# Expert tiles in two lists: 24 of 72 run among the last attention steps, weights packed in DRAM

**Profile.** One profiled execution on the slowest core, in us unless ns is written; L12 is line 12 of the kernel. 1 busy time (PEld: TensorE's weight loads), 2 busy tenths in 40 slices (PEclk: granted clock), 3 DMA queues, 4 the chain that ended last, 5 costly groups with the idle time before them and its releaser, 6 DMA issues.

```text
span 646.2 us, 13332 instructions
## 1 busy us (share of the span) xinstructions
PE 510.6 (79%) x3738; PEld 419.3 (65%) x3739; DVE 455.3 (70%) x1447; ACT 331.2 (51%) x866; POOL 272.3 (42%) x274
## 2 busy tenths in 40 slices
PE   5668989899898899898899984442059999999950
PEld 4454858668487586685776763431059999999940
DVE  7425486685888888889898877556727677776736
ACT  4064764476384765656656635332126555555520
POOL 7401025223252155636527455645615445444540
PEclk9568998999899999899999976755559999999985
DMA  7910000000000000001001000100212222222219
GB/s 165 266 28 1 1 1 1 2 2 1 0 2 2 2 1 26 10 1 34 1 2 34 2 30 5 34 26 29 71 45 63 65 63 65 64 63 63 69 50 356
DMA packets 34576, 28.13 MB, mean 44 GB/s; under 512 B 6823, under 2 KB 30265, under 8 KB 34528
## 3 DMA queue, kind: packets, MB, share of 16 engines
q1 hardware_dynamic: 24288, 16.45, 9.2%
q0 software_dynamic: 4352, 8.47, 4.0%
q10 hardware_dynamic: 5888, 2.62, 1.4%
HBM read 16.36 MB, written 11.67 MB: 43 GB/s over the span
## 4 chain that ended last, share of the span: by engine, by line
PE 46%; DVE 25%; issue 8%; POOL 7%; DMA 6%; ACT 5%; SPq 1%; DVEq 1%; POOLq 0%; ACTq 0%
PE pO L1104 7%; PE pO L880 5%; PE pS L1091 4%; PE pS L859 4%; DVE cacc L1220 4%; PE pA L1091 3%; POOL expert_rows L1788 3%; DVE x_tok L1382 3%; PE pG L787 2%; PE pG L890 2%; DVE lc L1237 2%; DMA expert_out<-yT,vext 2%; DVE PT L1278 2%; PE pG L959 2%; DMA ktok<-expert_out 1%
## 5 line engine op out<-in xcount | busy, mean ns | idle before, releaser
L1788 POOL DMA_INDIRECT expert_rows<-xrow,slot x64 | 64.6, 1010 | 31.2 <-issue 16.8
L880 PEld LDWEIGHTS pO<-vext,PT 128*128 128x128 f32 x512 | 62.6, 195 | 4.9 <-DVE PT L1278 3.4
L880 PE MATMUL pO<-vext,PT 128*128 128x64 f32 x512 | 63.7, 274 | 2.0 <-DVE PT L1278 1.6
L1278 DVE TENSOR_TENSOR PT<-pS,D 128x512 f32<-128x512 f32 x64 | 42.8, 685 | 20.4 <-PE pS L859 20.4
L711 ACT ACTIVATE sz<-pA,b1f 128x128 f32<-128x128 f32 x144 | 41.2, 369 | 30.6 <-PE pA L1091 30.6
L711 ACT ACTIVATE sx<-pS,b1f 128x128 f32<-128x128 f32 x144 | 41.2, 369 | 29.4 <-PE pS L1091 29.4
L538 ACT ACTIVATE D<-pA 128x512 f32<-128x512 f32 x64 | 38.1, 595 | 32.4 <-DVE PT L1278 20.5
L1781 POOL TENSOR_TENSOR var<-var,mhalf 128x16 f32<-128x16 f32 x16 | 49.0, 3063 | 12.9 <-DVE var L1310 12.8
L1837 POOL DMA_INDIRECT expert_out<-yT,vext x36 | 35.2, 978 | 45.0 <-DVE yT L1634 44.7
L1761 POOL TENSOR_TENSOR vs<-vext,gtok 128x1056 f32<-128x1056 f32 x7 | 13.8, 1966 | 95.4 <-ACT gtok L530 62.2
L1837 POOL DMA_INDIRECT expert_out<-yT,vs x36 | 35.7, 992 | 39.8 <-DVE yT L1634 32.7
(11 more groups left out here) (325 smaller groups left out, 1352.1 us busy)
## 6 DMA issues: line engine op xcount, KB each, us to landing
vs<-expert_rows SPq DMA_DIRECT2D x36, 65.0 KB
vext<-expert_rows SPq DMA_DIRECT2D x36, 65.0 KB
x_tok<-in_x SPq DMA_DIRECT2D x8, 256.0 KB, 7.1
w<-in_L_ffn_W SPq DMA_DIRECT2D x1, 2048.0 KB, 10.6
w<-in_L_ffn_W SPq DMA_DIRECT2D x8, 256.0 KB, 6.4
xT<-expert_out SPq DMA_DIRECT2D x4, 512.0 KB, 5.0
out<-x_tok ACTq DMA_DIRECT2D x8, 256.0 KB, 6.3
expert_rows<-xrow,slot POOLq DMA_INDIRECT x64, 2.3
```

Source lines behind the costliest of these rows:

```text
L880: last = mm(pO[b // 2][:, o:o + OS], PT[:, h % 2, b, :], vext2[t % 2][:, w:w + OS], start=False, stop=(h % HPH == HPH - 1), skip_group_che ...
L1278: v.tensor_tensor(PT[:, h % 2].rearrange("p b i -> p (b i)"), pS[h % 2][:, :], D[:, h % 2].rearrange("p b i -> p (b i)"), ALU.mult).then_i ...
L1788: g.indirect_dma_start(xs, bass.IndirectOffsetOnAxis(slot[:, k, b:b + 1].bitcast(U32), 0), xrow[:, b, k, :], None).then_inc(sem(f"scattere ...
```

**Old kernel.**

| | before |
|---|---|
| time, median of 3 runs | 651.68 us (651.17 to 654.03) |
| the profiled execution: its time, its span | 647.97 us, 646.2 us |
| busy: TensorE, VectorE, ScalarE, GpSimd | 510.6, 455.3, 331.2, 272.3 us |

**Reference program.**

```python
x = x + mlstm_block(group_norm(x))              # block 1: gated linear attention, 8 heads
t = to_tokens(x)
t = t + causal_attention(layer_norm(t))         # block 2: over the 4 batch entries at each place
t = t + ffn(layer_norm(t))                      # block 3: top 2 of 8 experts

def ffn(x, Wr, br, ln_g, ln_b, W1, b1, W2, b2):
    probs = softmax(xt @ Wr + br)
    top_p, top_idx = top_k(probs, 2)
    weights = top_p / top_p.sum(axis=-1, keepdims=True)
    xn = (xt - mean) * rsqrt(var + 1e-5)
    xe = xn[None] * ln_g[:, None] + ln_b[:, None]
    h = gelu(einsum('end,edh->enh', xe, W1) + b1[:, None])     # 128 -> 512
    y = einsum('enh,ehd->end', h, W2) + b2[:, None]            # 512 -> 128
    out = (weights * y of the two chosen experts).sum()
```

**Modification.** The expert tiles are made in two lists. The first list is made during step 7, when the rows of four blocks (0 to 3) have been counted: 24 tiles, all full, go through in three rounds whose instructions are woven by hand among those of steps 8 to 11 on every engine. The second list holds what is left, 48 tiles, in a loop of 6 rounds after the last step. W1, the bias b1 and the norm's scale and shift of each expert are written once to DRAM side by side (128 x 518 floats an expert), and SyncE loads one expert's pack for each tile into one of four buffers; VectorE's copies of W1 and b1 go. One tile's hidden product now takes one PSUM bank with one signal for all four parts, instead of two halves with a signal each, and the turned rows move from the banks pG to pS. The buffers of the expert part lie in xT, which is free once step 7 has read it. Some operations inside a step also change places.

```diff
+EARLY = 4
+FIRST = 24
+EARLY_ROUNDS = FIRST // UNROLL
+PACK = F + FK + 2
...
+        pack = nc.dram_tensor("expert_pack", [E, P, PACK], F32).ap()
...
+        w1p = sb("w1p", [P, WBUFS, PACK])
+        small = sb("small", [P, E, FK + 2])
...
@@ sync
+            sp.dma_start(pack[:, :, 0:F], a["L1_ffn_W1"]).then_inc(sem("packed"), 16)
...
+                sp.dma_start(pack[:, :, F:].rearrange("e p c -> p e c"), small[:, :, :]).then_inc(sem("packed"), 16)
...
+            def rows(row, u):
+                sp.dma_start(xin[u // 4][:, u % 4], xs[bass.ds(row, ROWS), :].rearrange("(j p) c -> p j c", p=P)
+                             ).then_inc(sem(f"rows_loaded{u}"), 16)
+            def weights(e, u):
+                sp.dma_start(w1p[:, u % WBUFS, :], pack[bass.ds(e, 1)].rearrange("e p c -> p (e c)")
+                             ).then_inc(sem(f"weights_loaded{u}"), 16)
+            def feed(r, u, more):
+                i = UNROLL * r + u
+                e = expert_of(i)
+                more = more or u < UNROLL - 2
+                row = row_of(i + 2) if more else None
+                sp.wait_ge(sem("gelu_done"), i - WBUFS + 1)
+                weights(e, u)
+                if more:
+                    v = (u + 2) % UNROLL
+                    if not (isinstance(r, int) and r == 0 and u < 6):
+                        sp.wait_ge(sem(f"y_sent{v}"), 16 * SUBS * (r + (0 if u < 6 else 1)))
+                    rows(row, v)
+            sp.wait_ge(sem("packed"), 16 * 2)
+            sp.wait_ge(sem("list_made"), 1)
+            for u in range(WBUFS):
+                weights(expert_of(u), u)
+            for k in range(2):
+                for b in range(B):
+                    sp.wait_ge(sem(f"scattered{k}{b}"), 16 * EARLY)
+            filled(sp, T - 1, "z1")
+            for u in range(WBUFS + 2):
+                rows(row_of(u), u)
+            for i in range(WBUFS, FIRST):
+                feed(i // UNROLL, i % UNROLL, i < FIRST - 2)
...
@@ scalar (excerpt of the woven order)
+            attn_turned(T - 2)
+            route_exp(T - 4)
+            send_rows(T - 4)
+            gelu(0, 0)
+            gelu(0, 1)
+            gelu(0, 2)
+            gelu(0, 3)
+            route_rows(T - 3)
+            gelu(0, 4)
+            gelu(0, 5)
+            attn_tanh(T - 2)
+            rows_turned(T - 3)
+            gelu(0, 6)
+            attn_exp(T - 2)
+            gelu(0, 7)
...
@@ tensor
             def hidden(r, u):
                 i = UNROLL * r + u
                 pe.wait_ge(sem("inputs_ready"), i + 1)
+                pe.wait_ge(sem(f"weights_loaded{u}"), 16 * (r + 1))
...
                 for k in range(FK):
-                    bank = (pA, pS)[u % 2][k // 2]
-                    last = mm(bank[:, ROWS * (k % 2):ROWS * (k % 2 + 1)], w1f[u % WBUFS][:, P * k:P * k + P],
+                    last = mm(pA[u % 2][:, ROWS * k:ROWS * k + ROWS], w1p[:, u % WBUFS, P * k:P * k + P],
                               xeT[:, u % WBUFS, :], start=True, stop=True)
-                    if k % 2 == 1:
-                        last.then_inc(sem("hidden_ready"), 1)
+                last.then_inc(sem("hidden_ready"), 1)
...
@@ tensor (excerpt of the woven order)
+            attn_turn(T - 2)
+            turn_heads(T - 1, 0)
+            first0 = early(0)
+            turn_in(0, 0)
+            counts(T - 4)
+            turn_in(0, 1)
+            hidden(0, 0)
+            turn_in(0, 2)
+            turn_heads(T - 1, 1)
+            hidden(0, 1)
+            result(0, 0, first0 & (E - 1))
+            turn_in(0, 3)
+            hidden(0, 2)
+            result(0, 1, (first0 >> (EBITS * 1)) & (E - 1))
...
@@ vector
+            def first_list():
+                dve.wait_ge(sem("pool_tables_made"), 1)
+                taken(dve, EARLY - 1, "count")
+                chain(v.tensor_tensor(cnt[:, :], offs[0:1, :], region0[0:1, :], ALU.subtract))
+                chain(v.tensor_scalar(tls[:, :], cnt[:, :], 1.0 / ROWS, 0.5 / ROWS - 0.5, ALU.mult, ALU.add))
...
+                places_of(0, FIRST).then_inc(sem("list_made"), 1)
...
             def inputs(r, u):
                 i = UNROLL * r + u
                 dve.wait_ge(sem("rows_turned"), i + 1)
-                v.tensor_scalar(xeT[:, u % WBUFS, :], pG[u % 2][:, 0:ROWS], lngbT[:, bass.ds(e, 1)],
-                                lngbT[:, bass.ds(e + E, 1)], ALU.mult, ALU.add).then_inc(sem("rows_scaled"), 1)
-                v.tensor_copy(w1f[u % WBUFS][:, :], w1[:, bass.ds(e, 1), :].rearrange("p e f -> p (e f)")
-                              ).then_inc(sem("inputs_ready"), 1)
-                v.tensor_copy(b1f[:, u % WBUFS, :], b1T[:, :, bass.ds(e, 1)].rearrange("p k e -> p (k e)")
-                              ).then_inc(sem("bias1_ready"), 1)
+                dve.wait_ge(sem(f"weights_loaded{u}"), 16 * (r + 1))
+                w = w1p[:, u % WBUFS, :]
+                v.tensor_scalar(xeT[:, u % WBUFS, :], pS[u % 2][:, 0:ROWS], w[:, F + FK:F + FK + 1],
+                                w[:, F + FK + 1:F + FK + 2], ALU.mult, ALU.add).then_inc(sem("inputs_ready"), 1)
...
@@ gpsimd (excerpt of the woven order)
+            row_scale(T - 4)
+            head_rstd(T - 1, 1)
+            send(0, 0)
+            mix_rstd(T - 3)
+            send(0, 1)
+            send(0, 2)
+            scatter(T - 4, 0)
+            send(0, 3)
+            send(0, 4)
+            scatter(T - 4, 1)
```

More of the change, by code:

```diff
@@ L86, in __init__ @@
         names += [(n, 0) for n in ("uq0", "uq1", "gtok")]
[L87 to L91, removed]
+        for t in range(T - 1):
+            names += [(n, t + lag) for n, lag in self.STEP if 0 <= t + lag < T]
+        names += self.TAIL
         self.place = {key: i for i, key in enumerate(names)}
@@ L396, in _ @@
                          bc(tail[:, :], 1, SUBS)).then_inc(sem("tails_written"), 16)
+            sp.wait_ge(sem("table_made"), 1)
+            for u in range(WBUFS):
+                sp.wait_ge(sem("gelu_done"), FIRST + u - WBUFS + 1)
+                weights(expert_of(FIRST + u), u)
             sp.wait_ge(sem("tails_written"), 16 * (E + 1))
@@ L400, in _ @@
                     sp.wait_ge(sem(f"scattered{k}{b}"), 16 * T)
[L401 to L406, removed]
-            for u in range(UNROLL):
[L409 to L414, removed]
+            for u in range(WBUFS + 2):
+                sp.wait_ge(sem(f"y_sent{u}"), 16 * SUBS * EARLY_ROUNDS)
+                rows(row_of(FIRST + u), u)
+            for u in range(WBUFS, UNROLL):
+                feed(EARLY_ROUNDS, u, True)
+            with sp.Fori(EARLY_ROUNDS + 1, ROUNDS - 1) as r:
+                for u in range(UNROLL):
+                    feed(r, u, True)
+            for u in range(UNROLL):
+                feed(ROUNDS - 1, u, False)
             for u in range(UNROLL):
@@ L619, in _, with gelu @@
             exps(0, 1)
+            def gelu(r, u):
+                i = UNROLL * r + u
+                if not (isinstance(r, int) and r == 0 and u < 2):
+                    act.wait_ge(sem("result_ready"), i - 1)
+                act.wait_ge(sem("hidden_ready"), i + 1)
+                for k in range(FK):
+                    nc.scalar.activation(hidT[u % 2][:, k, :], pA[u % 2][:, ROWS * k:ROWS * k + ROWS], ACT.Gelu,
+                                         bias=w1p[:, u % WBUFS, F + k:F + k + 1]
+                                         ).then_inc(sem("gelu_done" if k == FK - 1 else "gelu_part"), 1)
             def step(t):
@@ L635, in step @@
                     exps(t, 3)
+                if four:
+                    route_exp(t - 4)
                 if two:
@@ L697, in step @@
                     first_tap(t + 3, 1)
-            for t in range(T + 4):
+            for t in range(T - 1):
                 step(t)
[L702 to L709, removed]
-                    bank = (pA, pS)[u % 2][k // 2]
-                    nc.scalar.activation(hidT[u % 2][:, k, :], bank[:, ROWS * (k % 2):ROWS * (k % 2 + 1)], ACT.Gelu,
-                                         bias=b1f[:, u % WBUFS, k:k + 1]
-                                         ).then_inc(sem("gelu_done" if k == FK - 1 else "gelu_part"), 1)
@@ L715, in _ @@
-            for u in range(UNROLL):
-                gelu(0, u)
-            with act.Fori(1, ROUNDS) as r:
+            square(T - 2, 1)
+            exps(T - 1, 2)
+            attn_exp(T - 4)
+            attn_rows(T - 3)
+            exps(T - 1, 3)
+            attn_turned(T - 3)
+            exps(T - 1, 4)
+            route_exp(T - 5)
+            exps(T - 1, 5)
+            out_copy(T - 1, 0)
+            square(T - 1, 0)
+            send_rows(T - 5)
+            exps(T - 1, 6)
+            exps(T - 1, 7)
@@ new lines, in _ @@
+            gelu(1, 6)
+            attn_exp(T - 1)
+            route_exp(T - 2)
+            gelu(1, 7)
+            send_rows(T - 2)
+            gelu(2, 0)
+            gelu(2, 1)
+            gelu(2, 2)
+            route_rows(T - 1)
+            gelu(2, 3)
```

(256 more changed lines are left out.)

375 lines of the change are left out of this document (272 added, 103 removed).

**Estimate beforehand.** The last steps were taken as a chain across all engines with idle room, the expert loop as TensorE-bound. 651.7 less 48.4 saved, plus 15 stretch, 4 first list and 2 loop gave 624 us, range 606 to 648.

**Effect.** The kernel now needs 3.3% more time.

The changed kernel takes 675.2 us, median of 4 runs (672.7 to 675.85), against 652.86 us before (4 runs): a ratio of 1.0333, 95% interval 1.0287 to 1.0378. It is 3.3% slower, where 624 us were forecast. The profiled execution takes 672.7 us at a span of 670.9 us, against 646.2 us before.

What follows compares the result with a forecast made beforehand.

Steps and rivals of the forecast that it cites:

- The saving itself: Expert loop: taking 24 tiles of 2.02 us each out of it removes 48.4 us from the path that sets the end.
- The 4 us for the first list: Step 7: some twenty small VectorE operations, in a step that VectorE nearly fills, add 4 us.
- The stretch of the last steps: Last steps, 391 to 476 us: 24 tiles fit into idle time, with 15 us added by engines waiting and the lower clock.
- no engine is over its 85 us: Last steps with 24 tiles: TensorE about 70 of 85 us, VectorE 78, GpSimd 69, ScalarE 67, so the work fits.
- The loop: Expert loop after the steps: rows queue behind 265 KB of weights a tile, allowed 2 us for 48 tiles.
- TensorE stays the limit: Expert loop: 265 KB of weights a tile fit beside row traffic at DMA share 0.23, so TensorE still bounds; 2 us allowed.
- The strongest way to the other side: Slower kernel: engines block each other in the last steps, 40 us, and loop tiles cost 2.4 us; about 665 us, chance 0.11.
- rows held back by 265 KB loads: Slower case, expert loop: weight loads delay the rows, so each of 48 tiles costs 2.4 us instead of 2.02 (+18).

Runs made afterwards that it cites:

- the fixed expert: Against the changed kernel, SyncE loads a fixed expert's pack for each tile instead of reading the tile's expert from the list, same bytes; 664.35 us, ratio 1.0225.

**Why the prediction was wrong.**

The forecast was 651.7 - 48.4 + 15 + 4 + 2 = 624 us; 675.2 us were measured, 3.3% slower than before. The saving itself was right: 24 tiles less in a loop at 2.02 us each are 48.4 us. The 4 us for the first list look right only by luck: the last value products of step 7, in which the list is made, came 4.0 us later, but step 7 had grown by 7.6 us (VectorE is busy 6.5 us with the list, and TensorE waits for it), and the steps ahead of it ran 3.7 us earlier in that execution. Two terms were mis-sized by far more, by 28 and 24 us.

**The stretch of the last steps: 15 us forecast, 42.7 measured.** The step that failed was "no engine is over its 85 us", added up per engine from busy time. It was true (TensorE, the busiest, 79.6 us afterwards, VectorE 73.5) and said nothing about the time. The steps' end is a chain through all engines, 84.2 us from the last value products of step 7 to the landing of the last scatter; every engine runs its instructions in program order, so a tile's instruction put in front of the chain's next one delays the chain even if the engine is idle half the time. In the chain of the changed kernel 43.4 us are pieces of tiles and 83.8 us are the rest. With the tiles' instructions moved behind the steps on four engines and nothing else changed, the part up to the end of the last scatter instruction fell from 124.4 to 81.1 us (82.8 before). With no weight loads it stayed at 123.4 us, so late weights aren't the reason. The whole weave hides 18 us of the 24 tiles, by the time from step 7 to the loop's first tile with it (132.0 us) and without (150.0 us).

**The loop: 2 us forecast for 48 tiles, 26 measured (2.56 instead of 2.02 us a tile).** The step that failed was "TensorE stays the limit", argued from bandwidth: the DMA share did have room, 0.58 in the new loop, and the bytes were not the main point. The engine that issues was left out of the sum. SyncE had spent about 1.12 us a tile on a row load before (the reads of the row and the issue); with the read of the expert and the second load, both loads at addresses from registers, a tile's feed takes it 2.32 to 2.34 us where it waits for nothing, and SyncE becomes the slowest engine of the loop. Of the 0.54 us that a tile got slower, 0.32 stayed with a quarter of the weights' bytes (2.34 us a tile), and 0.22 went with the other three quarters. With the read of the expert left out and all bytes loaded the loop took 2.31 us; there a second limit was met, a ring of 9.30 us for 4 tiles, because in SyncE's program each weight load stands behind a wait for an earlier tile's output. With the rows loaded one tile later, which opens the ring, and the read in place it took 2.41 us, SyncE without a wait. With both, the read left out and the rows one tile later, it took 2.12 us with all 259 KB a tile: the bytes alone don't hold the loop.

The Trainium skill, "Perfetto Trace Analysis", section What "DMA-bound" means, lists the issuing engine's sequencer as a limit of its own beside the DMA engines, seen as a track that is solid DMA slices. The trace agrees in part: SyncE is the limit, but its two issues are 0.66 us of the 2.32 to 2.34 us, and the rest is reads of the lists and register work. The same section of the Trainium skill says that for this limit large descriptors are what matter; here they were no help, since with 259 KB a load SyncE without a wait was no faster than with 67 KB (2.41 and 2.34 us a tile). The Trainium skill, "DMA: Bandwidth & Descriptors", section Anatomy of one DMA — SWDGE (gpsimd) path, says that semaphore waits are made by the issuing sequencer ahead of dispatch and not by the DMA engines. The trace agrees, for loads that SyncE issues: with the read of the expert left out SyncE stood 26.8 of 90 us at the wait ahead of a row load, and the next weight load could not start before it.

**The main cause.** The kernel is slower because SyncE's feed of two loads a tile raised the loop from 2.02 to 2.56 us a tile, 26 us for 48 tiles, while the stretch, 42.7 us longer, had already taken nearly all of the 48.4 us saved. With no weight loads at all, so that the loop is back at 2.02 us a tile, the kernel takes 650.78 us, the same as before (ratio 1.0008, 0.9976 to 1.0039): in its trace 48.4 us are saved in the loop, and about 50 are spent, 40.5 in the stretch and 9.9 ahead of it, the first list among them. The other 3.2% come with the weight loads, by SyncE's instructions in the larger part and by their bytes in the smaller.

The strongest way to the other side had been named in the prediction, with 40 us of stretch and 2.4 us a tile for 665 us in all; it got the chance of 0.11 because idle time in the profile before was taken for room. Its reason for the loop (rows held back by 265 KB loads) was at most the smaller part, the 0.22 us a tile that go with three quarters of the bytes: in the main it was SyncE's instructions and their order.

What stays open: a feed with fewer instructions that still picks the right expert (the experts of 8 tiles packed in one word, as TensorE reads them) was not tried, nor a weave in which the tiles stand only in the chain's gaps, and it was not measured which engine's order lengthens the stretch most.

**What to carry to other kernels.**

Work that is woven into a chain is free only in the gaps of each engine's own program order: lay the chain's pieces out in time and put an instruction only where its engine waits, since busy shares of 60% on every engine can still mean that all added work is on the path. When a copy is replaced by a DMA for each tile, cost the issuing engine too: count the reads of indices, register operations, issues and waits that it runs in order for one tile, and compare that with the tile's time before looking at bytes. Loads with different waits on one queue engine tie their rings together, so the order of two loads in that program is a design choice.

**What the runs showed of the hardware.**

- Feeding one tile with two loads from DRAM at addresses read from lists cost SyncE 2.3 to 2.4 us, of which the two issues are 0.66 us (0.33 us each, at times up to 1.08); the rest is reads and register work. A feed with one address from a list (the fixed expert) was seen at 1.57 us, from one row load to the next.
- The traffic of the weights made other transfers slower at a DMA share of 0.58: landings of outputs went from 2.2 or 2.3 us (medians, share 0.23) to 2.8 to 3.65 us (those on the chain), of rows from 1.7 to 1.9 us (on the chain) to a median of 2.7 us; with a quarter of the bytes the medians were 2.3 and 1.9 us.
- The granted TensorE clock over the last steps rose from 0.57 to 0.77 with TensorE's busy share going from 27% to 60%; the tiles there still ran partly at the lower of the two levels (eight products in 1.7 us instead of 0.89).
